# A decoder layer on one core: another start, placement tables by batch, and down products mixed with gate and up units

### Which function is being tuned?

```python
def attn(x):                                  # 16 heads of 32
    p = x @ Wv.T + bv                         # q = k = v = p
    p = split_heads(p)
    out = softmax(p @ p.T / sqrt(32)) @ p
    return join(out) @ Wo.T + bo
def xattn(memory, query):                     # no projections
    k, v = split(memory, 2)                   # 512 columns each
    logits = (heads(query) / sqrt(32)) @ heads(k).T + b
    logits += -1e12 where key position >= seq_len
    return join(softmax(logits) @ heads(v))
def ffn(x):                                   # hidden width 1536, int weights / 127
    return (silu(x @ wg.T) * (x @ wu.T)) @ wd.T
x = x + attn(LN(x))
x = x + xattn(ctx, LN(x))
x = x + ffn(LN(x))
```

### What does the change do?

- The start: head group 0 of batch 0 is projected first (`lead`), for all tokens in one bank, transposed (`lead_t`) and sent into the stacks; projections of groups 1 to 3 follow, those of the last tokens among the first maxima. The first constant loads and the twelve loads of feed-forward weights move from SyncE's queue to ScalarE's. The tables of the mask are made earlier.
- The placements: one set of slots per step for all batches becomes three, for the first batch, the last one and those between, with other numbers in most of them. `LATE` is 0 in the first batch.
- The feed-forward layer: the down product of tokens 128 to 255 is cut into four pieces as before, and behind each piece stand three gate and up units of the second half of the tokens. It holds its bank of `work` for as long.
- The last pieces of the layer of batch 6 that are held back to the end of batch 7 are 21 instead of 19.

Core of the diff:

```diff
@@ -46,47 +46,104 @@
 MID = 40
 PERIOD = 2 * PHASE + MID
-LEAD = {SA: 22, CA: 30}
 Q_LAST_TILE = (1, 2, 3)
-LAG = 2
...
-DENOM = {SA: (24, 24, 24, 23), CA: (25, 23, 24, 24)}
...
+PLACES = {
+    "SUMS": {SA: "nppp", CA: "pppp"},
+    "LEAD": {SA: 22, CA: 30},
+    "LATE": 3,
+    "LAG": 2,
+    "DENOM": {SA: (24, 24, 24, 22), CA: (22, 23, 23, 24)},
+    "DIVIDE": (24, 28, 26, 23),
...
+FIRST = dict(PLACES, **{
+    "SUMS": {SA: "ppnp", CA: "pppp"},
+    "LATE": 0,
+    "DENOM": {SA: (23, 23, 24, 22), CA: (22, 21, 22, 24)},
...
+LAST = dict(PLACES, **{
+    "DENOM": {SA: (24, 24, 24, 22), CA: (24, 23, 24, 26)},
...
-LEVELS = (240, 310, 285, 300, 210, 290, 275, 225, 220)
+LEVELS = (235, 310, 285, 300, 210, 295, 275, 225, 220)
 ROOM = 400
 TANH, SILU, HIDDEN = 0, 1, 2
-HOLD, HOLD_AT = 19, -4
...
+TO_HALF = (9, 15, 23, 31, 39, 48, 56, 64, 72, 80, 87, 95)
+HOLD, HOLD_AT = 21, -4
+def places(b):
+    return FIRST if b == 0 else LAST if b == B - 1 else PLACES
...
-    out = []
-    for hf in (0, 1):
-        for m in range(MH):
-            out.append((GATE_UP, [(0, ("gate_up", b, hf, m, 0))]))
-            out.append((GATE_UP, [(0, ("gate_up", b, hf, m, 1)), (TANH, ("tanh", b, hf, m)),
-                                  (SILU, ("silu", b, hf, m)), (HIDDEN, ("hidden", b, hf, m))]))
-        for t in (2 * hf, 2 * hf + 1):
-            for m in range(0, MH, 3):
-                out.append((DOWN, [(0, ("down", b, hf, t, (m, m + 1, m + 2)))]))
-            out[-1][1].append((1, ("down_add", b, hf, t)))
-    return out
+
+
+    def unit(hf, m):
+        return [(GATE_UP, [(0, ("gate_up", b, hf, m, 0))]),
+                (GATE_UP, [(0, ("gate_up", b, hf, m, 1)), (TANH, ("tanh", b, hf, m)),
+                           (SILU, ("silu", b, hf, m)), (HIDDEN, ("hidden", b, hf, m))])]
+
+    def down(hf, t):
+        out = [(DOWN, [(0, ("down", b, hf, t, (m, m + 1, m + 2)))]) for m in range(0, MH, 3)]
+        out[-1][1].append((1, ("down_add", b, hf, t)))
+        return out
+    out = [piece for m in range(MH) for piece in unit(0, m)] + down(0, 0)
+    for n, piece in enumerate(down(0, 1)):
+        out += [piece] + [p for m in range(3 * n, 3 * n + 3) for p in unit(1, m)]
+    return out + down(1, 2) + down(1, 3)
...
+        p = places(b)
...
+    at = min(slots)
+    for k in range(KD):
+        put(at + k // 2, OTHER, ("proj", 0, T - 1, k))
+    put(at + 2, OTHER, ("proj_add", 0, T - 1), ("proj_t", 0, T - 2), ("proj_lo", 0, T - 2))
+    put(at + 3, OTHER, ("proj_t", 0, T - 1), ("proj_lo", 0, T - 1), ("stack_proj", 0, 1))
+    for g in (2, 3):
+        put(sa_slot(0, STACK_AT[g - 2]), AFTER, ("stack_proj", 0, g))
+
+    put(sa_slot(0, TO_HALF[0] - 6), OTHER, ("load_weights", 0))
     for c in range(MH):
-        put(sa_slot(0, 3 + 7 * c), OTHER, ("weights", c))
-        put(sa_slot(0, 9 + 7 * c), OTHER, ("to_half", c))
+        if c + 1 < MH:
+            put(sa_slot(0, TO_HALF[c]), OTHER, ("load_weights", c + 1))
+        put(sa_slot(0, TO_HALF[c]), OTHER, ("to_half", c))
...
-    first += [("weight_v",), ("scale", 1, 0, 0), ("scale", 1, 0, 1), ("norm", 1, 0, 0), ("scale", 1, 0, 2),
-              ("norm", 1, 0, 1), ("norm_lo", 1, 0, 0), ("scale", 1, 0, 3), ("norm", 1, 0, 2), ("norm_lo", 1, 0, 1)]
-    for t in range(T):
+    first += [("weight_v",), ("tables",), ("scale", 1, 0, 0), ("scale", 1, 0, 1), ("norm", 1, 0, 0), ("scale", 1, 0, 2),
+              ("norm", 1, 0, 1), ("norm_lo", 1, 0, 0), ("scale", 1, 0, 3), ("lead", 0), ("norm", 1, 0, 2),
+              ("norm_lo", 1, 0, 1), ("lead", 1), ("norm", 1, 0, 3), ("norm_lo", 1, 0, 2), ("norm_lo", 1, 0, 3),
+              ("lead", 2), ("lead", 3), ("weight_o",), ("lead_add",), ("lead_t",), ("lead_lo",), ("stack_proj", 0, 0),
+              ("weight_o_lo",)]
+    for t in (0, 1, 2):
         first += [("proj", 0, t, k) for k in range(KD)] + [("proj_add", 0, t)]
-        if t == 0:
-            first += [("norm_lo", 1, 0, 2), ("norm", 1, 0, 3), ("norm_lo", 1, 0, 3)]
-        else:
+        if t:
             first += [("proj_t", 0, t - 1), ("proj_lo", 0, t - 1)]
-        if t == 1:
-            first += [("weight_o",)]
-    first += [("proj_t", 0, T - 1), ("proj_lo", 0, T - 1)]
-    first += [("stack_proj", 0, g) for g in range(G)] + [("tables",)]
...
             load_ordered(0)
-            for g in range(G):
-                sp.dma_start(k_stack[96:97, g], row_consts[0:1, 0:HG * S].rearrange("r (j s) -> r j s", j=HG)
-                             ).then_inc(stack_sa[g], 16)
             sp.dma_start(wv_raw, wvT.rearrange("(k p) e -> p k e", p=P)).then_inc(wraw_in[0], 16)
             sp.dma_start(bvb[:], bv.rearrange("(o d) -> o d", o=1).broadcast_to([P, D])).then_inc(consts_in, 16)
             sp.dma_start(bob[:], bo.rearrange("(o d) -> o d", o=1).broadcast_to([P, D])).then_inc(consts_in, 16)
-            sp.dma_start(pos8, positions.broadcast_to([B, S])).then_inc(consts_in, 16)
-            sp.dma_start(bias8, key_bias.rearrange("(o d) -> o d", o=1).broadcast_to([B, S])).then_inc(consts_in, 16)
-            sp.dma_start(len8i, lens).then_inc(consts_in, 16)
-            sp.dma_start(lens_i[:], lens.rearrange("b o -> o b").broadcast_to([P, B])).then_inc(consts_in, 16)
             sp.dma_start(res[0][:], x[0].rearrange("(t p) d -> p t d", p=P)).then_inc(x_in, 16)
             sp.dma_start(wo_raw, woT.rearrange("(k p) e -> p k e", p=P)).then_inc(wraw_in[1], 16)
...
-                elif kind == "weights":
-                    c = step[1]
-                    need(sp, w_int, c - 1)
-                    src, k = divmod(c, KD)
-                    if src < 2:
-                        sp.dma_start(w_raw[:, c % 2], (wgT, wuT)[src][P * k:P * (k + 1), :]
-                                     ).then_inc(wraw_in[c % 2], 16)
...
+                elif kind == "lead":
+
+                    t = step[1]
+                    if t == 0:
+                        claim(("lead",))
+                        pe.wait_ge(w_lo, 1)
+                    wait_released(pe, ("norm", 1, 0, t))
+                    for k in range(KD):
+                        for n, (a, c) in enumerate(((0, 0), (0, 1), (1, 0))):
+                            last = nc.tensor.matmul(bank_of(("lead",))[:, P * t:P * (t + 1)],
+                                                    actT[:, a, k, P * t:P * (t + 1)], wv[:, c, k, 0:P],
+                                                    start=k == 0 and n == 0, stop=k == KD - 1 and n == 2)
+                    if t == T - 1:
+                        last.then_inc(lead_done, 1)
+                elif kind == "lead_t":
+                    claim(step)
+                    wait_released(pe, ("lead",))
+                    for t in range(T):
+                        last = nc.tensor.transpose(bank_of(step)[:, P * t:P * (t + 1)], v_self[:, t, 0:P], ident[:])
+                    last.then_inc(lead_t, 1)
...
+            act.dma_start(pos8, positions.broadcast_to([B, S])).then_inc(tables_in, 16)
+            act.dma_start(bias8, key_bias.rearrange("(o d) -> o d", o=1).broadcast_to([B, S])).then_inc(tables_in, 16)
+            act.dma_start(len8i, lens).then_inc(tables_in, 16)
+            act.dma_start(lens_i[:], lens.rearrange("b o -> o b").broadcast_to([P, B])).then_inc(tables_in, 16)
+            for g in range(G):
+                act.dma_start(k_stack[96:97, g], row_consts[0:1, 0:HG * S].rearrange("r (j s) -> r j s", j=HG)
+                              ).then_inc(stack_sa[g], 16)
             weight_hi(0, wv_raw, wv)
...
+                    wait_released(act, ("lead_t",) if g == 0 else ("proj_t", b, T - 1))
...
+                dve.wait_ge(tables_in, 16 * 4)
...
-                    dve.wait_ge(consts_in, 16 * 6)
...
+                elif kind == "lead_add":
+                    bank = w.bank(("lead",))
+                    dve.wait_ge(lead_done, 1)
+                    dve.wait_ge(consts_in, 16 * 2)
+                    nc.vector.scalar_tensor_tensor(v_self[:, :, 0:P], work[:, bank, :].rearrange("p (t e) -> p t e", t=T),
+                                                   1.0 / (SX * SW), bvb[:, 0:P].unsqueeze(1).broadcast_to([P, T, P]),
+                                                   ALU.mult, ALU.add).then_inc(work_free[bank], 1)
+                elif kind == "lead_lo":
+                    bank = w.bank(("lead_t",))
+                    dve.wait_ge(lead_hi, 1)
+                    nc.vector.scalar_tensor_tensor(pqT[:, 1, 0, :], work[:, bank, :], SP_, pqT[:, 0, 0, :],
+                                                   ALU.mult, ALU.subtract).then_inc(work_free[bank], 1)
```

More of the change, by code:

```diff
@@ L67 @@
[L67 to L80, removed]
+PLACES = {
[5 more added lines that the diff above has]
+    "DIVIDE": (24, 28, 26, 23),
+    "DIVIDE_STEP": (1, 0, 0, 1),
+    "FOLD": (30, 32, 26, 28),
+    "OUT_AT": (33, 34, 30, 31),
+    "OUT_ADD": (37, 39, 35, 33),
+    "STATS2": (39, 39, 36, 37),
+    "SCALE2": (41, 41, 38, 40),
+    "NORM2": (45, 42, 41, 41),
+    "BACK": (29, 30, 28, 28),
```

(155 more changed lines are left out.)

81 lines of the change are left out of this document (31 added, 50 removed).

### What did one profiled run look like?

One profiled execution on the slowest core, in us unless ns is written; L12 is line 12 of the kernel. 1 busy time (PEld: TensorE's weight loads), 2 busy tenths in 40 slices (PEclk: granted clock), 3 DMA queues, 4 the chain that ended last, 5 costly groups with the idle time before them and its releaser, 6 DMA issues.

```text
span 1744.8 us, 34369 instructions
## 1 busy us (share of the span) xinstructions
PE 1624.6 (93%) x13184; PEld 874.8 (50%) x13184; DVE 1205.2 (69%) x2203; ACT 989.2 (57%) x1903; POOL 1149.6 (66%) x810
## 2 busy tenths in 40 slices
PE   4876999999999999999999999999999999999899
PEld 2232435564465545654465644655456544654366
DVE  4766658685777768686687767776686857777142
ACT  2573667546663567636674566735676356745532
POOL 0482589647893598917896478935989278955931
PEclk9786999999999999999999999999999999999899
DMA  6633062103412034111421034120441123210000
GB/s 167 164 125 99 10 119 63 48 22 55 123 36 52 9 73 124 46 31 29 106 78 45 17 55 125 33 59 1 80 117 46 32 37 74 72 45 16 1 13 25
DMA packets 109397, 107.84 MB, mean 62 GB/s; under 512 B 38297, under 2 KB 87833, under 8 KB 108209
## 3 DMA queue, kind: packets, MB, share of 16 engines
q1 hardware_dynamic: 105458, 103.80, 24.1%
q10 hardware_dynamic: 3776, 1.84, 0.8%
HBM read 46.58 MB, written 8.41 MB: 32 GB/s over the span
## 4 chain that ended last, share of the span: by engine, by line
PE 74%; DVE 11%; issue 4%; ACT 4%; POOL 3%; DMA 2%; SPq 1%; ACTq 0%; DVEq 0%; POOLq 0%
PE work L835 17%; PE score_a L742 11%; PE score_b L758 10%; PE work L853 7%; PE attn L770 6%; PE attn L776 6%; DVE negmax L1089 5%; PE work L818 5%; PE work L713 4%; PE work L790 4%; DVE work L1104 2%; ACT probs L942 2%; PE work L701 2%; POOL acc L1218 1%; DVE actT L1065 1%
## 5 line engine op out<-in xcount | busy, mean ns | idle before, releaser
L1089 DVE TENSOR_REDUCE negmax<-score_a 128x1 f32<-128x512 f32 x1024 | 674.6, 683 | 275.4 <-PE score_a L742 271.2
L942 ACT ACTIVATE probs<-score_b 128x512 f32<-128x512 f32 x1024 | 585.2, 597 | 321.7 <-PE score_b L758 299.8
L742 PE MATMUL score_a<-k_stack,q_stack 99*128 99x512 f16 (+1 forms) x1024 | 397.3, 396 | 56.0 <-DVE negmax L1089 37.0
L758 PE MATMUL score_b<-q_stack,k_stack 100*128 100x512 f16 (+1 forms) x1024 | 392.0, 387 | 26.3 <-ACT probs L942 22.7
L1201 POOL TENSOR_TENSOR acc<-probs 128x1024 f32<-128x1024 f32 x128 | 300.0, 2366 | 118.1 <-PE work L790 96.5
L1241 POOL TENSOR_TENSOR hid<-hraw,hid 128x256 f16<-128x256 f32 x192 | 129.1, 673 | 207.0 <-ACT hid L988 207.0
L1225 POOL TENSOR_TENSOR acc<-acc,probs 128x1024 f32<-128x1024 f32 x112 | 263.2, 2363 | 0.0
L1218 POOL TENSOR_TENSOR acc<-acc,probs 128x1024 f32<-128x1024 f32 x112 | 261.8, 2360 | 0.0
L742 PEld LDWEIGHTS score_a<-k_stack,q_stack 99*128 99x128 f16 (+1 forms) x1024 | 100.1, 98 | 261.9 <-DVE negmax L1089 145.6
L835 PE MATMUL work<-x3T,wg 128*128 128x256 f16 x1536 | 200.2, 273 | 4.3 <-DVE actT L1065 4.3
L835 PE MATMUL work<-x3T,wu 128*128 128x256 f16 x1536 | 200.0, 273 | 0.0
(11 more groups left out here) (83 smaller groups left out, 1699.7 us busy)
## 6 DMA issues: line engine op xcount, KB each, us to landing
k_stack<-pqT SPq DMA_DIRECT2D x192, 128.0 KB
q_stack<-pqT SPq DMA_DIRECT2D x84, 128.0 KB
xin<-in_x SPq DMA_DIRECT2D x32, 256.0 KB, 7.6
res<-in_x SPq DMA_DIRECT2D x8, 1024.0 KB, 5.2
v_ctx<-in_ctx SPq DMA_DIRECT2D x8, 1024.0 KB, 6.2
keyT<-in_ctx_kT SPq DMA_DIRECT2D x32, 256.0 KB, 3.2
out<-res SPq DMA_DIRECT2D x32, 256.0 KB, 2.3
q_stack<-actT SPq DMA_DIRECT2D x96, 64.0 KB
```

The lines of the kernel that those rows point to most:

```text
L742: nc.tensor.matmul(score_a[:, n % 2, :], q_stack[0:K_MAX[x_], g, j, P * t:P * (t + 1)], k_stack[0:K_MAX[x_], g, j, :], start=True, stop=Tr ...
L758: nc.tensor.matmul(score_b[:, n % 2, :], k_stack[0:rows, g, j, P * kt:P * (kt + 1)], q_stack[0:rows, g, j, :], start=True, stop=True).then ...
L942: nc.scalar.activation(probs[:, kt, j, :], score_b[:, n % 2, :], ACT.Exp, scale=(1.0 / (SP_ * SP_ * DH ** 0.5), 1.0 / CA_SCORE)[x_]).then_ ...
L1089: nc.vector.tensor_reduce(negmax[:, g % 2, T * j + t:T * j + t + 1], score_a[:, n % 2, :], AX_X, ALU.max, negate=True).then_inc(max_done, 1)
```

### How fast was the old version?

| | |
|---|---|
| measured, median of 3 runs | 1746.39 us (1745.24 to 1749.97) |
| profiled execution, its time | 1746.59 us |
| its span | 1744.8 us |
| TensorE busy (matmuls) | 1624.6 us, 93% |
| VectorE busy | 1205.2 us, 69% |
| GpSimd busy | 1149.6 us, 66% |
| ScalarE busy | 989.2 us, 57% |
| TensorE's share of the chain that ended last | 74% |
| TensorE's wait for the maxima of VectorE, 40 to 1700 us | 37.0 us |
| TensorE's wait for the exponentials of ScalarE, same stretch | 22.7 us |

### Did it help?

The edit cost 1.2% of the run time.

The changed kernel takes 1765.84 us (median of 5 runs, 1760.93 to 1770.43); the kernel before took 1745.71 us (median of 5 runs beside it, 1742.29 to 1749.97). The ratio is 1.0115, with a 95% interval of 1.0095 to 1.0135: slower, by 20 us. The span of the profiled execution is 1764.0 us, 19.2 us over that of before.

The account below looks back on a forecast made before the run. The prediction took TensorE to bound the kernel from batch 1 on. It summed 6 (start) + 2 (batch 0) + 1.5 (end) + 1 (between) = 10.5 us of gain, so 1736 us, likely range 1726 to 1744 us.

Parts of the forecast that it names:

- dispatch at about 25 us, first score near 33 us: At the start: head group 0 sent off at about 25 us, first score near 33 us, 7.5 us earlier.
- the 6 claimed: At the start: about 6 us gained on the path, after 1 to 2 us lost to VectorE passes between first maxima.
- Batch 0, +2 us: In batch 0, between 131 and 175 us: new placements win back 2 us of TensorE's large idle time.
- The end, 1 to 2 us: At the end of the kernel: the new placements win back 1 to 2 us of idle time, summed as 1.5.
- The long-held bank costs nothing when the layer stands alone: Feed-forward layer alone at the end: banks are free 1.3 us after products, inside the next unit's 1.74 us; no cost.
- The strongest rival: Inside periods: two banks left, TensorE waits 1.5 us more in each of seven, batch 0 gain lost; 1752 us; slower 0.07.
- 1 us between: Between batch 0 and the end: 45 us of idle time spread thinly over seven periods, 1 us of it won back.

### Why was the prediction wrong?

The forecast was 1736 us, 10 us faster, with 7% for slower; it came out 20 us slower.

- **The step that failed, and the main cause.** The sum gave the batches between the first and the last a gain of 1 us, and the longer hold of a bank by the interleaved down product no cost. The changed kernel puts eighteen gate and up pieces between the four parts of one down product. By its placement this keeps one of the three `work` banks from slot 83 to slot 111 of a steady period, where it was slot 83 to 90: from the middle of the gap between self and cross attention into cross attention. Shift rows, transposes, norms and gate units share the other two. With the interleaving taken out and the last token tile's second layer norm at its old slots, the kernel takes 1740.45 us; with only the interleaving put back, 1765.64 us: 25.2 us for it. Between 300 and 1500 us TensorE then loses 19.8 us of work, and 15.7 us of that are waits that end when another instruction frees a bank. In the changed kernel itself such waits are new too, 9.2 us for VectorE's last pass over a gate and up unit and 5.0 us for the copy of a shift row, and a steady batch takes 205.4 us instead of 202.4. With the bank held as long but the matmuls in their old order (and the norm late), the same 5.0 us for the shift row came, the kernel took 1776.97 us against 1772.09 with the bank given back, and a batch at full clock 207.0 us against 204.6. So holding the bank costs by itself. How the 25.2 us divide between the held bank and the mixed order is not shown, as no run holds the bank in the old order with the norm early.
- **A second cause hides behind it.** The new slots, priced as a gain only, have the statistics, scale and transposes of the last token tile's second layer norm 2, 2 and 1 slots later. The queries of that tile go through a DMA before the last maxima of the first cross-attention head group, so the delay is on the path. With the down product in one stretch it costs 1772.09 - 1740.45 = 31.6 us: 3.1 us in a batch at full clock, and some 8 us more in three batches in which the granted clock of TensorE fell to half at that wait (from 1.00 at 365 us to 0.50 at 367 us in the first of them). With the interleaving it costs 0.2 us: the waits for a bank take up the same gap, and those for the late norm and its queries shrink from 5.9 + 11.9 to 2.7 + 0.7 us per 1200. This is why undoing either part alone brought nothing, and why the two do not add up.
- **The start: a third of the size, then lost.** The step "dispatch at about 25 us, first score near 33 us" missed: 28.75 and 36.03 us. The transfer was as said (7.3 us for 7.6), and so were the mask tables (3.2 us of VectorE's time). TensorE waited 3.7 us for VectorE's passes between the products of the first group, with the mask tables ahead of them. Then the other projections' passes stretched the first 16 maxima from 11.8 to 13.9 us (score product to shift row's transpose), and only 2.0 us of the 6 claimed reached the exponentials. What the sum lacked is a cost further on: parts of the stacks, which had been sent while nothing else ran, are now under way with the loads when the second head group's 4 KB shift row is needed. It took 9.3 us from issue to landing, TensorE waited 6.9 us (0.8 before), and the DMA engines were busy for 94% of 62 to 79 us (58% before). With the start, the first batch's slots and the two more held pieces alone the kernel took 1748.67 us against 1745.21 us. With the weight loads issued on SyncE's queue again, the row still took 6.5 us, and with the same start and the loads on ScalarE's queue 7.1 to 9.3 us in six kernels, so a part of the queue in it is not shown. The Trainium skill (DMA: Bandwidth & Descriptors, section "Issuing engines are not separate DMA queues") says that DMAs started by ScalarE, SyncE or GpSimd run on the same 16 engines and interleave; the 6.5 us, over twice the 3.1 us of before, agree.
- **Batch 0, +2 us: lost in the same wait.** It took 195.1 us instead of 189.3. Without the 6.1 us by which the wait for the shift row grew it would be 189.0 us, by that estimate 0.3 us less than before; for the six other kernels with the same order of steps in batch 0 the same estimate gives 187.0 to 192.2 us. So what the first batch's slots brought is not resolved. TensorE's granted clock was also lower between 44 and 87 us, 0.61 after 0.78, and what that costs is not separated.
- **The end, 1 to 2 us: about right.** From batch 7's first exponential of self attention to the end it is 2.1 us shorter.
- **"The long-held bank costs nothing when the layer stands alone": right, and asked in the wrong place.** After the start of the last exponential the changed kernel needs 95.0 us, before it was 95.4. The price was taken from the last layer, where a unit takes 1.74 us and its bank is free 1.3 us after its products. The other seven layers run among transposes, norms and shift rows. There the claim is not free.
- **The strongest rival named the right mechanism,** two banks left for everything else, and priced it at 1.5 us per batch and 1752 us. Its own terms, 7 x 1.5 us and the 2 us of batch 0 on top of 1736, give 1748.5 us. Against the same kernel without the interleaving it is 205.7 - 201.4 = 4.3 us per batch. The miss was to give it 7% instead of counting who claims banks in the 40 middle slots and the first of cross attention.
- **"1 us between":** the new slots without the late norm gain 1.0 us per batch (201.4 against 202.4), some 6 us in batches 1 to 6. That gain was there, and neither cause let it show.

On the banks, the Trainium skill (PSUM — Partial Sum Buffer, section "PSUM: the matmul accumulator") gives 8 banks per partition and at most one bank per matmul output. The kernel has 2 + 2 for scores, 1 for values and 3 in `work`, which is all 8; no run here tried more.

### What carries over to other kernels?

An accumulation that is kept open between other work costs a bank for all that time: count, slot by slot, who else claims one, and price it in the busiest stretch, not in the one where it stands alone. When two parts of a change sit in the same gap, undoing one alone can show nothing, or a loss; measure all four combinations. Compare batches at the same granted clock before the times are put down to one part. And an earlier start moves transfers as well as work: see what small, urgent transfer they now meet.

### What was not expected of the hardware and the schedule?

- In a list order shared by all engines, one to two slots on one chain were worth 31.6 us over the kernel, with the same instructions: 3.1 us in a batch at full clock (204.6 and 201.5), and some 8 us by falls of TensorE's granted clock in three batches.
- A DMA of 4 KB took 3.1 us to land in the kernel before, with the DMA engines busy for 58% of 62 to 79 us, and 6.5 to 9.3 us with the new start, at 86 to 94%.
- The order of steps was the same through batch 0 in the seven kernels with the new start, and their traces show 192.1 to 195.6 us for it, so a difference of 3 us there in single traces settles nothing.
- The queue from which the large loads were issued moved the kernel's time by less than the runs tell apart (1763.49 and 1765.84 us).
